# A GRU over 64 steps: the order of the opening products, of the bias rows and of two weight differences

**Trace summary.** The page is one execution under the profiler, slowest core; times in us unless marked ns, Lnnn a source line. Parts: engine busy times, 40 slices in busy tenths (PEclk is TensorE's granted clock), DMA queues, the critical chain, the costliest instruction groups (busy, mean ns, idle before and its releaser), DMA issues.

```text
span 1055.8 us, 13183 instructions
## 1 busy us (share of the span) xinstructions
PE 1042.0 (99%) x4442; PEld 832.8 (79%) x4442; DVE 568.5 (54%) x1263; ACT 487.6 (46%) x1100; POOL 268.3 (25%) x271
## 2 busy tenths in 40 slices
PE   9899999999999999999999999999999999999997
PEld 5678888888888888888888888888888888888885
DVE  7765464554554554645545545545455455455454
ACT  7454444453444544444534445435445344454342
POOL 3332213323123322133221233221232212332310
PEclk9999999999999999999999999999999999999999
DMA  8010101101101101011011011010110110110100
GB/s 300 20 34 27 40 21 40 40 20 40 40 20 40 39 20 40 20 40 40 20 40 40 20 40 40 20 40 23 37 40 20 40 40 20 40 40 20 40 30 21
DMA packets 22340, 40.82 MB, mean 39 GB/s; under 512 B 2348, under 2 KB 2604, under 8 KB 22328
## 3 DMA queue, kind: packets, MB, share of 16 engines
q1 hardware_dynamic: 22184, 40.40, 11.5%
q10 hardware_dynamic: 144, 0.26, 0.1%
HBM read 23.88 MB, written 16.78 MB: 39 GB/s over the span
## 4 chain that ended last, share of the span: by engine, by line
PE 94%; DVE 3%; ACT 2%; issue 1%; DMA 0%; POOL 0%; DVEq 0%; ACTq 0%; POOLq 0%
PE ps_a L260 24%; PE ps_hn L260 16%; PE ps_in L260 16%; PE ps_c L260 12%; PE ps_b L260 12%; PE ps_d L260 8%; PE ps_f L260 4%; DVE raw L621 1%; DVE wh_lo L618 1%; ACT hT L414 1%; DVE wr_lo L618 0%; DMA x_raw<-x_t 0%; DVE hT_lo L639 0%; DVE wn_lo L618 0%; DVE wh_hi L648 0%
## 5 line engine op out<-in xcount | busy, mean ns | idle before, releaser
L542 POOL TENSOR_TENSOR x_lo<-x_raw,x_hi 128x512 fp32r<-128x512 f32 x64 | 85.2, 1331 | 466.5 <-ACT x_hi L414 466.5
L679 DVE TENSOR_TENSOR scratch<-scratch,ps_hn 128x512 f32<-128x512 f32 x64 | 44.1, 689 | 287.8 <-PE ps_hn L260 287.8
L414 ACT ACTIVATE hT<-hT_blocks 32x128 f32<-32x128 f32 x441 | 135.9, 308 | 58.0 <-DVE hT_blocks L625 53.6
L542 POOL TENSOR_TENSOR s_lo<-s_raw,s_hi 128x512 fp32r<-128x512 f32 x62 | 91.8, 1480 | 226.3 <-ACT s_hi L414 226.3
L633 DVE COPY hT<-hT_blocks 32x128 f32<-32x128 f32 x567 | 123.5, 218 | 8.9
L260 PE MATMUL ps_in<-wn_hi,x_hi 128*128 128x512 f32 x256 | 101.4, 396 | 2.3 <-ACT ps_in L414 2.3
L260 PE MATMUL ps_in<-wn_hi,x_lo 128*128 128x512 f32 x256 | 101.2, 396 | 0.0
L260 PE MATMUL ps_hn<-wh_hi,hT_hi 128*128 128x512 f32 x256 | 101.2, 396 | 0.0
L260 PE MATMUL ps_hn<-wh_lo,hT_hi 128*128 128x512 f32 x256 | 101.2, 396 | 0.0
L260 PE MATMUL ps_hn<-wh_hi,hT_lo 128*128 128x512 f32 x256 | 101.2, 396 | 0.0
L260 PE MATMUL ps_in<-wn_lo,x_hi 128*128 128x512 f32 x256 | 101.2, 395 | 0.0
(11 more groups left out here) (138 smaller groups left out, 2408.7 us busy)
## 6 DMA issues: line engine op xcount, KB each, us to landing
x_raw<-x_t SPq DMA_DIRECT2D x63, 256.0 KB, 2.6
out_t<-out_both SPq DMA_DIRECT2D x63, 256.0 KB, 2.0
raw<-w_ih SPq DMA_DIRECT2D x4, 512.0 KB, 5.6
raw<-w_ih SPq DMA_DIRECT2D x4, 256.0 KB, 4.6
scratch<-w_hh SPq DMA_DIRECT2D x2, 512.0 KB, 8.2
raw<-w_hh SPq DMA_DIRECT2D x2, 512.0 KB, 5.9
out_both<-w_hh SPq DMA_DIRECT2D x1, 512.0 KB, 9.1
s_raw<-w_hh SPq DMA_DIRECT2D x1, 512.0 KB, 10.0
```

The lines of the kernel that those rows point to most:

```text
L414: return nc.scalar.activation(to, what, ACT.Copy)
L542: return tt(to, what, hi.bitcast(f32), sub)
L679: tt(r_ghn, r_gate, ps_hn[:, :], mult).then_inc(r_ghn_ready, 1)
```

**Old kernel.**

| | us |
|---|---|
| median of 3 runs | 1059.37 (1058.13 to 1059.64) |
| profiled execution | 1058.05 |
| its span | 1055.8 |
| TensorE matmuls busy | 1042.0 (99%) |
| TensorE weight loads busy | 832.8 (79%) |
| VectorE busy | 568.5 (54%) |
| ScalarE busy | 487.6 (46%) |
| GpSimd busy | 268.3 (25%) |

**Computes.**

```python
def cell(h, x):                     # h, x: 128 x 512
    gi = x @ W_ih + b_ih            # W_ih, W_hh: 512 x 1536
    gh = h @ W_hh + b_hh
    i_r, i_z, i_n = jnp.split(gi, 3, axis=-1)
    h_r, h_z, h_n = jnp.split(gh, 3, axis=-1)
    r = jax.nn.sigmoid(i_r + h_r)
    z = jax.nn.sigmoid(i_z + h_z)
    n = jnp.tanh(i_n + r * h_n)
    h_new = (1.0 - z) * n + z * h
    return (h_new, h_new)
...
x = x + scan(cell, cond, x)         # x: 128 x 64 x 512
```

**Patch.** On TensorE, `first_reset_products` takes its twelve products in another order: the high product of chunk 1 comes before the low one of chunk 0, and the products of the input's low part are taken between those of the later chunks. The products of both inputs' reset gates now stand ahead of the seven bias products; the biases of `ps_a[0]` and `ps_c` are added instead of opening the bank. Step 1's first product on `ps_a[1]` moves ahead of its new-gate inputs, and the wait for all four kept biases moves behind step 0. ScalarE keeps the biases later, between the rounding of weights, and rounds PT1 and PT2 inside step 0 instead of ahead of it. VectorE makes the differences PT1 and PT2 behind step 0's reset-and-new part, and their low parts behind the new state, ahead of the transpose; before, all of these came ahead of step 0's gates.

```diff
--- before.py
+++ after.py
@@ -352,37 +352,50 @@
             for n in range(WARM_UP):
                 nc.tensor.matmul(ps_f[:, :], blank[:, 0:P], blank, start=True, stop=True)
 
-            def first_reset_products(out, a_hi, a_lo, hi_ready, lo_ready, first):
+            def first_reset_products(out, a_hi, a_lo, hi_ready, lo_ready):
 
                 chunk = [slice(c * P, (c + 1) * P) for c in range(C)]
+
+                def product(c, a, parts, hi=0, lo=0, **flags):
+                    if hi:
+                        pe.wait_ge(w_hi_ready, hi)
+                    if lo:
+                        pe.wait_ge(w_lo_ready[PR[c]], lo)
+                    add_product(out, a[:, chunk[c]], parts[:, (R11, R21)[c // HC], c % HC, :], **flags)
+
                 pe.wait_ge(hi_ready, 1)
-                for c in range(C):
-                    factor = (R11, R21)[c // HC]
-                    pe.wait_ge(w_hi_ready, PR[c] + 1)
-                    add_product(out, a_hi[:, chunk[c]], wr_hi[:, factor, c % HC, :], first=first and c == 0)
-                    pe.wait_ge(w_lo_ready[PR[c]], 1)
-                    add_product(out, a_hi[:, chunk[c]], wr_lo[:, factor, c % HC, :])
+                product(0, a_hi, wr_hi, hi=1, first=True)
+                product(1, a_hi, wr_hi, hi=2)
+                product(0, a_hi, wr_lo, lo=1)
                 pe.wait_ge(lo_ready, 1)
-                for c in range(C):
-                    add_product(out, a_lo[:, chunk[c]], wr_hi[:, (R11, R21)[c // HC], c % HC, :], last=c == C - 1)
-
-            first_reset_products(ps_c, x0_hi, x0_lo, x0_hi_ready, x0_lo_ready, True)
+                product(0, a_lo, wr_hi)
+                product(1, a_lo, wr_hi)
+                product(2, a_hi, wr_hi, hi=3)
+                product(1, a_hi, wr_lo, lo=1)
+                product(2, a_lo, wr_hi)
+                product(3, a_hi, wr_hi, hi=4)
+                product(3, a_lo, wr_hi)
+                product(2, a_hi, wr_lo, lo=1)
+                product(3, a_hi, wr_lo, lo=1)
+
+            first_reset_products(ps_c, x0_hi, x0_lo, x0_hi_ready, x0_lo_ready)
+            first_reset_products(ps_a[0], x1_hi, x1_lo, x1_hi_ready, x1_lo_ready)
             pe.wait_ge(pick_ready, 6)
             pe.wait_ge(bias_hi_ready, 1)
             pe.wait_ge(bias_lo_ready, 1)
-            for out, n in ((ps_in, BIAS_IN), (ps_hn, BIAS_HN), (ps_a[1], BIAS_R), (ps_d, BIAS_ZR), (ps_a[0], BIAS_R),
-                           (ps_b, BIAS_ZR)):
+            for out, n in ((ps_in, BIAS_IN), (ps_hn, BIAS_HN), (ps_a[1], BIAS_R), (ps_d, BIAS_ZR), (ps_b, BIAS_ZR)):
                 spread_bias(out, n)
-            spread_bias(ps_c, BIAS_R, first=False)
-            first_reset_products(ps_a[0], x1_hi, x1_lo, x1_hi_ready, x1_lo_ready, False)
+            for out in (ps_a[0], ps_c):
+                spread_bias(out, BIAS_R, first=False)
             plain_products(ps_b, x0_hi, x0_lo, ((R12, (PZ0,)), (R22, (PZ1,))))
             pe.wait_ge(bias_kept, 1)
             new_gate_inputs(x0_hi, x0_lo, 0, first=True)
+            pe.wait_ge(bias_kept, 2)
+            state_step(0, ps_c, ps_b, True)
             pe.wait_ge(bias_kept, 4)
-            state_step(0, ps_c, ps_b, True)
             plain_products(ps_d, x1_hi, x1_lo, ((R12, ()), (R22, ())))
+            first_product(1, 1)
             new_gate_inputs(x1_hi, x1_lo, 1)
-            first_product(1, 1)
             for n in (PT1, PT2):
                 pe.wait_ge(w_lo_ready[n], 1)
             fifth_and_sixth_products(1, 1)
@@ -447,16 +460,22 @@
             copy(x1_hi[:, :], x_raw[1][:, :]).then_inc(x1_hi_ready, 1)
             round_piece(PZ0)
             round_piece(PZ1)
-            act.wait_ge(bias_in_bank, 7)
-            copy(bias[:, BIAS_IN, :], ps_in[:, :]).then_inc(bias_kept, 1)
+            def keep(n, bank_):
+                copy(bias[:, n, :], bank_[:, :]).then_inc(bias_kept, 1)
+
             round_piece(PN0)
             round_piece(PN1)
+            act.wait_ge(bias_in_bank, 7)
+            keep(BIAS_IN, ps_in)
             act.wait_ge(cond_t_loaded, 16)
             round_state()
-            for n, bank_ in ((BIAS_HN, ps_hn), (BIAS_R, ps_a[1]), (BIAS_ZR, ps_d)):
-                copy(bias[:, n, :], bank_[:, :]).then_inc(bias_kept, 1)
-            for n in (*PH, PT1, PT2):
+            round_piece(PH[0])
+            round_piece(PH[1])
+            keep(BIAS_HN, ps_hn)
+            for n in PH[2:]:
                 round_piece(n)
+            keep(BIAS_R, ps_a[1])
+            keep(BIAS_ZR, ps_d)
 
             def first_step(p, turn, k, first=False, more=True):
 
@@ -479,6 +498,9 @@
                 act.wait_ge(z_sum_ready, t + 1)
                 nc.scalar.activation(z_gate, ps_b[:, :], ACT.Sigmoid).then_inc(z_ready, 1)
                 seed(ps_in, BIAS_IN, seed_in_ready)
+                if first:
+                    round_piece(PT1)
+                    round_piece(PT2)
                 if more:
                     act.wait_ge(p1_done, p + 1)
                     copy(ps_c[:, :], ps_a[1 - k][:, :]).then_inc(c_ready, 1)
@@ -648,16 +670,9 @@
             tt(bias_row[low, :], bias_raw[low, :], bias_row[low, :].bitcast(f32), sub).then_inc(bias_lo_ready, 1)
             for n in (PZ0, PZ1, PN0, PN1):
                 low_piece(n)
-            dve.wait_ge(w_lo_ready[PZ0], 1)
-            difference(PT1, raw[:, RAW12, :, :], raw[:, RAW11, :, :])
             split_state(1)
             for n in PH:
                 low_piece(n)
-            dve.wait_ge(w_lo_ready[PZ1], 1)
-            dve.wait_ge(t_raw_ready[PT1], 1)
-            difference(PT2, raw[:, RAW22, :, :], raw[:, RAW12, :, :])
-            low_piece(PT1)
-            low_piece(PT2)
             dve.wait_ge(cond_loaded, 16)
 
             def combine_b(p, q):
@@ -681,10 +696,19 @@
                 dve.wait_ge(in_sum_ready, t + 1)
                 tt(n_gate, r_ghn, ps_in[:, :], add).then_inc(pre_n_ready, 1)
 
+            def first_differences():
+                dve.wait_ge(w_lo_ready[PZ0], 1)
+                difference(PT1, raw[:, RAW12, :, :], raw[:, RAW11, :, :])
+                dve.wait_ge(w_lo_ready[PZ1], 1)
+                dve.wait_ge(t_raw_ready[PT1], 1)
+                difference(PT2, raw[:, RAW22, :, :], raw[:, RAW12, :, :])
+
             def step(base, u, first_ring=False):
                 t = base + u
                 s, prev = u % 2, (u + 1) % 2
                 reset_and_new(t)
+                if first_ring and u == 0:
+                    first_differences()
                 dve.wait_ge(n_ready, t + 1)
                 tt(h_less_n, h[prev][:, :], n_gate, sub).then_inc(h_less_n_ready, 1)
                 dve.wait_ge(h_less_n_ready, t + 1)
@@ -692,6 +716,9 @@
                 tt(h_less_n, z_gate, h_less_n, mult).then_inc(z_part_ready, 1)
                 dve.wait_ge(z_part_ready, t + 1)
                 tt(h[s][:, :], n_gate, h_less_n, add).then_inc(h_ready, 1)
+                if first_ring and u == 0:
+                    low_piece(PT1)
+                    low_piece(PT2)
                 transpose_state(t, s, first_ring and u == 0)
                 split_state(t + 2)
                 dve.wait_ge(moved_by_vector, t + 1)
```

**After the run.** New time over old: 0.998, so close to no change.

The changed kernel takes 1057.6 us (median of 22 runs, 1055.52 to 1058.4); the kernel before took 1059.49 us in runs on the same chip (22 runs, 1057.72 to 1060.81). The ratio is 0.998, with a 95% interval of 0.9974 to 0.9986: about 2 us faster, half of the 4.0 us forecast. The forecast was 1055.4 us with a range up to 1057.5, worked out from the 1059.37 us of the first three runs; 0.998 of that is 1057.3 us, just inside the range, while the median of 1057.6 itself lies just outside it.

The account below looks back on a forecast made before the run. TensorE, busy 1042.0 of 1055.8 us, bounds the kernel; of 5.8 us idle before step 1, about 1.5 returns at hT_lo. Step 1 starts 3.9 us earlier and the rest shifts with it: 1055.4 us, range 1053.8 to 1057.5.

Parts of the forecast that it names:

- the opening: TensorE's opening products: ready products fill the waits for wr_lo, group ends near 9.9 instead of 11.4 us, gain about 1.5.
- TensorE bounds the kernel and only its idle time before step 1 can be won: Whole kernel: TensorE busy 1042.0 of 1055.8 us; four gaps before step 1's first state product, 5.8 us in all.
- near 30.3 instead of 33.1: GpSimd's chain in step 0: starts earlier, right behind the bias difference, and delivers its sum near 30.3 us, not 33.1.
- near 37: Transpose before step 1: near 37 us (37.49 before), with two low pieces (2.4 us) right ahead of it.
- up to 2.28 us each: VectorE's two differences, now in step 0's gates: up to 2.28 us each beside GpSimd.
- the forecast's 3.9 us at step 1: Step 1's start: 3.9 us earlier than 44.18 us, and what follows shifts with it.
- the 2.27 us go, and the 0.87 too: TensorE's waits before step 1's input products (2.27 us) and for ps_c (0.87) vanish; ps_in's seed lands near 32.4.
- The way to no gain that was named: VectorE's differences and low pieces stretch to about 9 us, transpose past 40, step 1 near 44.2, time 1059.5; same: 0.11.

**Why the direction was right and the size half of it.**

**What made the kernel faster.** The main cause is that step 0's gates no longer stand behind PT1's and PT2's differences and rounding. ScalarE copied x0_hi at 25.83 us instead of 29.10, GpSimd's sum was ready at 32.0 instead of 33.1, tanh came 1.13 us earlier, and the copy to ps_c and the seed of ps_hn, which had kept ScalarE from its block moves until 40.95 us, were done at about 37. The moves then started at 39.29, 1.66 us earlier, and step 1's state products at 42.53 instead of 44.18; the last weight piece was rounded 0.64 us later in the trace after, so this gain was made in spite of slower loading. With the opening put back to its old order and all else as changed, the kernel took 1056.93 us, 0.9982 of before; with the new opening alone it took 1059.47, 1.0003 of before. The whole change is at 1057.6, 0.998. So the gain lies in the part that moved the differences, the low pieces, ScalarE's rounding and step 1's first product. Of it, the order of step 1's products is worth 0.4 to 0.7 us: without it the kernel took 1058.02 us, 0.9987 of before, with an interval that overlaps that of 0.998. The differences and the rounding were not put back one without the other.

**Right: TensorE bounds the kernel and only its idle time before step 1 can be won.** Its busy time is 1041.9 us after and 1042.0 before, and the two traces run in parallel from step 1 until the last steps, where the clock fell in the one after.

**Won in part, and worth next to nothing: the opening.** The forecast gave it 1.5 us, which weights and biases would carry on; it brought 1.04 us by step 0's state products. It was carried no further. The last weight of W_hh was rounded at 23.9 us, and rounding, kept biases, GpSimd's sum, tanh, new state and transpose follow it without any TensorE product of the opening. The opening alone made TensorE wait 3.53 us instead of 2.27 for the seed of ps_in. The forecast's own sum for step 1 went by VectorE's path and so did not need the 1.5 us, but the text counted them among the gains.

**Wrong in size: GpSimd's sum "near 30.3 instead of 33.1" and the transpose "near 37".** The sum was there at 32.0 us and the transpose started at 38.55. The forecast let GpSimd slow VectorE's differences and forgot that VectorE slows GpSimd: the halves of the sum took 1.72 and 1.60 us beside the differences, 1.85 us more than the 0.74 and 0.73 of before. That alone is more than the 1.7 us by which the sum missed the forecast: GpSimd began it at 28.6 us, and two halves of 0.74 us would have ended near 30.2. VectorE's differences, for which the forecast had up to 2.28 us each, took 3.02 together. When GpSimd's bias difference no longer stood ahead of the sum, this brought the subtraction from the new gate to 31.01 us, and yet the transpose only to 38.17: the low pieces took 3.45 us instead of 2.35. With GpSimd's second pair of sums and the bias difference held back until the first transpose they took 2.35, the transpose came at 36.47, and VectorE's nine moves took 3.99 us instead of 2.07 when GpSimd's work was put beside them. Step 1 began at 42.62 us in the first case (about 0.5 of it the low clock of TensorE in that stretch) and at 42.16 in the second, beside 42.53 with the change alone. Most of what was missing of the forecast's 3.9 us at step 1 went into these two engines' work behind the last weight, which overlapped little wherever it was put.

**Too short: from the transpose to step 1.** The forecast put the transpose near 37 us and step 1 3.9 us ahead of 44.18, at 40.3, which leaves 3.3 us between them. It took 3.98 us, and 3.97 or 3.98 also with the opening put back, with the low pieces ahead of the new state, and with step 1's products in their old order. These 0.7 us and the 1.55 us by which the transpose was late make up the 2.25 us that step 1 missed.

**Wrong: "the 2.27 us go, and the 0.87 too".** They became 0.78 us before ps_in, as the seed ended near 34.15 and not 32.4, and 1.46 us for the second low piece, which ended at 38.63: a wait of TensorE that the forecast did not have.

The way to no gain that was named, VectorE stretched to about 9 us until the transpose passes 40 us, came halfway in its effect, a transpose at 38.55 instead of 37, but not by its route: differences and low pieces took 5.4 us (3.02 and 2.35), and it was GpSimd's sum that was stretched.

**What to carry to other kernels.**

Find the chain that ends last before crediting an engine with what it finishes earlier: 1.04 us won on TensorE in the opening were worth at most 0.3, since VectorE, GpSimd and ScalarE set the next start. Where VectorE and GpSimd both work on operands in SBUF, plan with the sum of their times rather than with the longer one (of 2.8 us of GpSimd's work beside the moves, 1.9 came back as their delay), and price the delay in both directions; then ask whether either engine's work can leave the chain altogether, which was not tried here. And compare medians with their clocks before reading two profiled spans: one low-clock stretch cost 1.5 us here, most of what the whole change was worth.

**What the runs showed of the hardware.**

VectorE and GpSimd hold each other up, in both directions: the sum's half of 128x256 took 0.73 us alone and 1.72 beside a VectorE difference; a VectorE product of 128x512 took 0.69 alone and 1.66 beside GpSimd's low part; two low pieces 2.35 and 3.45; nine copies of 32x128 2.07 and 3.99. GpSimd's spans in a profile are rough, but the starts of successive instructions say the same: from the sum's first half to what follows its second it is 1.51 us before and 3.35 after. Which engine started first decided who waited: the sum's first half took 0.72 to 0.75 us in the four runs in which it began 0.3 to 0.5 us ahead of VectorE's difference, and 1.72 and 1.77 in the two in which it began 0.23 and 0.05 us behind it. The Trainium skill, "SBUF — State Buffer", section "Who interferes with whom", says that the two engines share one pair of ports, as an exclusive lock, and that a VectorE instruction with two inputs in SBUF contends with a GpSimd instruction that reads SBUF; of copies in a two-port mode it says that whoever issues first has the pair for the whole instruction. The durations agree as far as they go: the extra time, 0.97 us on the product and 0.99 on the half sum, is no more than one instruction of the other engine lasts. In which mode the copies ran, no run here shows.

TensorE's clock fell to the 1.2 GHz level behind some of its waits and not behind others: behind 3.53 us with the opening alone (0.55 over 36 to 39 us), and behind 1.92, 2.27 and 2.47 us before or near step 1 in the three runs that moved the low pieces and GpSimd's work; but not behind 2.27 us in step 0 before. At the end of the kernel every profiled execution has the same wait of 1.92 or 1.93 us, and the clock fell behind it in three of the eight. The Trainium skill, "TensorE: Matmul & The Clock Gate", section "What's actually happening", describes the clock as gated by how busy TensorE has been. These traces agree in that every fall stands behind a wait; the length of the wait alone did not decide it.

The price depended on the place. At the end it was 1.5 us (996.0 us from step 2 to the end, beside 994.5 without the fall). At step 1 it went whole into the time with the opening alone, whose span was 1057.5 us. It was absorbed with the low pieces early: the clock was 0.56 over 42 to 45 us, yet step 1 started 0.77 us and step 2 (58.87) still 0.78 us ahead of the changed kernel, because the waits of 0.38 and 0.83 us that stood there were gone.
